# A Strassen product and an attention product side by side on TensorE: reading one unit's bank sums in two parts, and moving the normalisation by half a unit

### What does this kernel compute?

```python
deg = maximum((adj != 0).sum(-1), 1)[:, None]
dinv = rsqrt(deg)
pooled = (dinv * (adj + eye) * dinv) @ x + x
x1 = ln(x + relu(pooled @ W0 + b0))

sum_a = adj @ x1                                   # also for the second gate
attn_a = sigmoid(concat([sum_a, x1], 1) @ Wa.T + ba)
attn_b = sigmoid(concat([sum_a, x1], 1) @ Wb.T + bb)
h = x1 @ W_sa
scores = (h @ a_left)[:, None] + (h @ a_right)[None, :]
e = where(adj != 0, exp(-leaky_relu(scores, 0.01)), 0)
x_a = (e / (e.sum(1, keepdims=True) + 1e-5)) @ h
x_b = adj @ (x1 @ W_gcnb) + b_gcnb
out = ln(x1 + sigmoid(attn_a * x_a + attn_b * x_b))
```

### What was edited?

The read of the four banks is split: banks 0 and 1 (M5, M2) are copied and summed under semaphores of their own (`low_m52`, `sums_52`), banks 2 and 3 (M6, M7) later (`low_m67`, `sums_67`). M3 and M4 of the next unit wait for the first alone, M1 for the second. Each byte difference is signalled by itself. ScalarE makes the first exponential chunk of the next unit ahead of the copies and of `high_chunk(s, 3)`; its `norm` of a unit comes in the next step, behind that chunk. VectorE's `attend` and `statistics` come one chunk later. Before the first unit, the last forms and differences are made ahead of the clamp of `slb`, which waits for GpSimd; units 0 and 1 get an order of their own, with the differences, `middle(1)` and the sums of unit 1 earlier, and TensorE's M1 and M6 ahead of its first chunk. In the last unit TensorE finishes row tile 0 before tile 1, and each tile is attended, normalised and stored by itself. No arithmetic is added or left out.

```diff
--- before.py
+++ after.py
...
-            def low_all(u):
+            def low_m52(u):
+                gate(act, S["prod_done"], u * NPROD + 6, "passed_act")
+                gate(act, S["mid_read"], u * 2 + 1, "passed_act")
+                act.copy(lc[:, 0:2, :], ps[:, 0:2, P + 2:2 * P + 4]).then_inc(S["low_m52"], 1)
+            def low_m67(u):
                 gate(act, S["prod_done"], u * NPROD + NPROD, "passed_act")
                 gate(act, S["mid_read"], u * 2 + 2, "passed_act")
-                act.copy(lc[:, 0:2, :], ps[:, 0:2, P + 2:2 * P + 4])
-                act.copy(lc[:, 2:4, 0:P], ps[:, 2:4, P:2 * P]).then_inc(S["low_all"], 1)
-            def act_step(s, m, nth, first=False, second=False):
+                act.copy(lc[:, 2:4, 0:P], ps[:, 2:4, P:2 * P]).then_inc(S["low_m67"], 1)
+            def act_step(s, m, nth, ramp=False, second=False):
                 n = 1 - m
-                if not first:
-                    low_all(s)
-                high_chunk(s, 3, first)
                 exp_chunk(s + 1, n, 0, nth)
+                if not ramp:
+                    low_m52(s)
+                    norm(s - 2, second)
+                high_chunk(s, 3)
+                if not ramp:
+                    low_m67(s)
                 gates(s, m)
                 exp_chunk(s + 1, n, 1)
                 high_chunk(s + 1, 0)
-                if not first:
-                    sigmoid(s - 1)
                 low_m34(s + 1)
-                gated(s, m, first)
                 exp_chunk(s + 1, n, 2)
                 high_chunk(s + 1, 1)
+                sigmoid(s - 1)
+                gated(s, m)
                 low_m1(s + 1)
-                if not first:
-                    norm(s - 1, second)
                 exp_chunk(s + 1, n, 3)
                 high_chunk(s + 1, 2)
...
+            act_step(1, 1, 2, ramp=True)
+            act_step(2, 0, 2, second=True)
             with act.Fori(1, NPAN // 2 - 1) as k:
                 act_step(k * 2 + 1, 1, k + 2)
                 act_step(k * 2 + 2, 0, k + 2)
-            low_all(NPAN - 1)
+            low_m52(NPAN - 1)
+            norm(NPAN - 3)
             high_chunk(NPAN - 1, 3)
+            low_m67(NPAN - 1)
             gates(NPAN - 1, 1)
             sigmoid(NPAN - 2)
             gated(NPAN - 1, 1)
             norm(NPAN - 2)
-            sigmoid(NPAN - 1)
-            norm(NPAN - 1)
+            for e in range(2):
+                act.wait_ge(S["attend_done"], NPAN + e)
+                act.activation(sg[:, e, :], sg[:, e, :], ACT.Tanh, scale=sc[:, HINVA]).then_inc(S["sigmoid_ready"], 1)
+                act.wait_ge(S["yshift_ready"], NPAN + e)
+                if e == 0:
+                    act.wait_ge(out_sent, 16 * (NPAN - 1))
+                c, b = RS2.start + e, SH2.start + e
+                act.activation(ot[:, e, :], sg[:, e, :], ACT.Identity, scale=sc1[:, c:c + 1], bias=sc1[:, b:b + 1]
+                               ).then_inc(S["out_ready"], 1)
...
             g_sums(dve, NP - 1)
             dve.tensor_scalar(nsb[:], ex[:, :, 3], -(1 - SLOPE), None, ALU.mult).then_inc(S["slb_ready"], 1)
+            forms_lo(NP - 1)
+            for op in DIFF_ORDER:
+                difference(0, op, NP - 2, NP).then_inc(S["diff_ready"], 1)
             for m in range(2):
                 dve.wait_ge(slb_in[m], 16)
             dve.wait_ge(S["nmax_ready"], 1)
             dve.tensor_scalar(slb[:], slb[:], sc[:, NMAX], None, ALU.min).then_inc(S["slb_ready"], 1)
-            forms_lo(NP - 1)
-            for op in range(NDIFF):
...
-            def all_differences(u, slot):
+            def some_differences(u, slot, ops):
                 gate(dve, S["prod_done"], u * NPROD, "passed_dve")
-                for op in range(NDIFF):
-                    d_ = difference(slot, op)
-                d_.then_inc(S["diff_ready"], 1)
+                for op in ops:
+                    difference(slot, op).then_inc(S["diff_ready"], 1)
             def middle(u):
...
-            def combine(u, first=False):
+            def sums_52(u, first=False):
                 wq = w[:].rearrange("p e (h c) -> p (e h) c", c=P)
-                gate(dve, S["low_all"], u + 1, "passed_dve")
-                st.then(dve.tensor_tensor(s52[:], ps[:, 0:2, 0:P + 2], lc[:, 0:2, :], ALU.add))
-                dve.tensor_tensor(s67[:], ps[:, 2:4, 0:P], lc[:, 2:4, 0:P], ALU.add).then_inc(S["acc_read"], 1)
+                gate(dve, S["low_m52"], u + 1, "passed_dve")
+                dve.tensor_tensor(s52[:], ps[:, 0:2, 0:P + 2], lc[:, 0:2, :], ALU.add).then_inc(S["m52_read"], 1)
                 if not first:
                     gate(dve, S["gated_ready"], u, "passed_dve")
-                st.sync()
+                gate(dve, S["m52_read"], u + 1, "passed_dve")
                 for e, c in ((0, 0), (1, P)):
                     e_ = dve.tensor_tensor(two(EXT, 2)[:, e, :], s52[:, e, c:c + 2], m34[:, e, c:c + 2], ALU.add)
                 e_.then_inc(S["ext_ready"], 1)
                 st.then(dve.tensor_tensor(wq[:, 1:3, :], halves(s52), halves(m34), ALU.add))
-                gate(dve, S["acc_read"], u + 1, "passed_dve")
+            def sums_67(u):
+                wq = w[:].rearrange("p e (h c) -> p (e h) c", c=P)
+                gate(dve, S["low_m67"], u + 1, "passed_dve")
+                dve.tensor_tensor(s67[:], ps[:, 2:4, 0:P], lc[:, 2:4, 0:P], ALU.add).then_inc(S["m67_read"], 1)
+                gate(dve, S["m67_read"], u + 1, "passed_dve")
                 st.then(dve.tensor_tensor(s67[:], s67[:], t134[:].unsqueeze(1).broadcast_to([P, 2, P]), ALU.add))
                 st.sync()
                 dve.tensor_tensor(wq[:, 0:4:3, :], s67[:], wq[:, 1:3, :], ALU.subtract).then_inc(S["comb_ready"], 1)
...
+            def attend_tile(s, m, e):
+                one = lambda part: sc1[:, part.start + e:part.start + e + 1]
+                h = ps[:, 4 + 2 * m + e, :]
+                dve.wait_ge(S["tile_done"], e + 1)
+                st.then(dve.tensor_tensor(one(D2), h[:, D:HC], epsr[:, s * 2 + e:s * 2 + e + 1], ALU.add))
+                st.sync()
+                st.then(dve.reciprocal(one(RE2), one(D2)))
+                dve.wait_ge(S["gated_ready"], s + 1)
+                st.sync()
+                st.then(dve.scalar_tensor_tensor(out=one(CE), in0=one(RE2), scalar=KAPPA * EDGE_VAL / 2,
+                                                 in1=two(ATT[m], 2)[:, 0, e:e + 1], op0=ALU.mult, op1=ALU.mult))
+                if e == 0:
+                    dve.wait_ge(S["out_ready"], s)
+                st.sync()
+                dve.scalar_tensor_tensor(out=sg[:, e, :], in0=h[:, 0:D], scalar=one(CE), in1=wb[:, e, :],
+                                         op0=ALU.mult, op1=ALU.add).then_inc(S["attend_done"], 1)
+                dve.wait_ge(S["sigmoid_ready"], s + e + 1)
+                dve.wait_ge(x1r_in, s * 16 + 16)
+                st.then(dve.scalar_tensor_tensor(out=sg[:, e, :], in0=sg[:, e, :], scalar=0.5, in1=x1r[:, e, :],
+                                                 op0=ALU.mult, op1=ALU.add))
+                st.sync()
+                st.then(dve.bn_stats(two(BN2, 6)[:, e, :], sg[:, e, :]))
+                st.sync()
+                st.then(dve.bn_aggr(two(MV2, 2)[:, e, :], two(BN2, 6)[:, e, :]))
+                st.sync()
+                dve.tensor_scalar(one(VE2), two(MV2, 2)[:, e, 1:2], EPS, None, ALU.add).then_inc(S["ystat_ready"], 1)
             def dve_step(s, m, nth, second=False):
                 n = 1 - m
-                combine(s)
-                low_chunk(s, 3)
+                if not second:
+                    sums_52(s)
+                    low_chunk(s, 3)
+                    sums_67(s)
+                else:
+                    low_chunk(s, 3)
                 gate(dve, panel_in[n], nth * 16, "passed_dve")
-                all_differences(s + 1, n)
+                some_differences(s + 1, n, DIFF_ORDER)
                 mask_chunk(s + 1, n, 0)
-                attend(s - 1, n, second)
                 low_chunk(s + 1, 0)
                 mask_chunk(s + 1, n, 1)
                 middle(s + 1)
-                statistics(s - 1)
+                attend(s - 1, n, second)
                 low_chunk(s + 1, 1)
                 mask_chunk(s + 1, n, 2)
                 middle_m1(s + 1)
+                statistics(s - 1)
                 low_chunk(s + 1, 2)
                 mask_chunk(s + 1, n, 3)
             middle(0)
+            middle_m1(0)
             row_factors()
-            middle_m1(0)
-            mask_chunk(0, 0, 0)
             for i in range(2):
                 dve.wait_ge(h_out[i], 16 * (T - 2) // 2)
-            combine(0, first=True)
+            sums_52(0, first=True)
+            mask_chunk(0, 0, 0)
+            sums_67(0)
+            dve.wait_ge(panel_in[1], 16)
+            some_differences(1, 1, DIFF_ORDER[0:2])
+            low_chunk(0, 0)
             mask_chunk(0, 0, 1)
-            low_chunk(0, 0)
```

(140 more changed lines are left out.)

### What does the profiler show before the change?

One profiled execution on the slowest core, in us unless ns is written; L12 is line 12 of the kernel. 1 busy time (PEld: TensorE's weight loads), 2 busy tenths in 40 slices (PEclk: granted clock), 3 DMA queues, 4 the chain that ended last, 5 costly groups with the idle time before them and its releaser, 6 DMA issues.

```text
span 941.2 us, 20334 instructions
## 1 busy us (share of the span) xinstructions
PE 871.1 (93%) x7573; PEld 760.5 (81%) x7573; DVE 656.1 (70%) x1140; ACT 586.5 (62%) x1244; POOL 195.7 (21%) x216
## 2 busy tenths in 40 slices
PE   8979999999999978699998999999889989899895
PEld 6757888888888857588877888788778878788784
DVE  5776556556555558786877976976977967868774
ACT  4744565555555246975775776766757756756752
POOL 1023333334243211012201201111021021022011
PEclk9989999999999988799999999999999999999998
DMA  9859899999996350111020120120120120110001
GB/s 318 308 207 367 309 351 331 358 354 310 344 361 215 122 198 12 51 52 45 31 74 23 50 73 22 50 72 22 50 72 22 50 72 11 61 49 23 24 23 34
DMA packets 67674, 130.02 MB, mean 138 GB/s; under 512 B 6528, under 2 KB 30112, under 8 KB 63136
## 3 DMA queue, kind: packets, MB, share of 16 engines
q1 hardware_dynamic: 58688, 120.87, 36.7%
q10 hardware_dynamic: 8928, 8.38, 2.7%
HBM read 99.87 MB, written 29.36 MB: 137 GB/s over the span
## 4 chain that ended last, share of the span: by engine, by line
PE 32%; DVE 22%; ACT 17%; issue 16%; POOL 6%; DMA 3%; SPq 1%; ACTq 1%; DVEq 1%; POOLq 0%
PE ps L1228 21%; DVE ec L1035 10%; ACT ec L624 9%; ACT em L633 5%; PE ps L1263 5%; DVE dd L898 4%; POOL sc L453 4%; PE ps L1316 3%; PE ps L1362 3%; DMA strip<-in_adj_dram 2%; POOL sc L457 2%; DMA xs<-in_x_dram 1%; DVE sg L1112 1%; DVE sc L1116 1%; PE ps L1248 1%
## 5 line engine op out<-in xcount | busy, mean ns | idle before, releaser
L1362 PE MATMUL ps<-fb,em 128*128 128x257 f16 x3072 | 347.7, 273 | 0.6 <-DVE em L1042 0.6
L1362 PEld LDWEIGHTS ps<-fb,em 128*128 128x128 f16 x3072 | 300.5, 98 | 38.2 <-issue 0.9
L1228 PE MATMUL ps<-y,codes 128*128 128x257 f16 x2048 | 240.5, 275 | 3.3 <-DVE y L801 3.3
L1042 DVE SCALAR_TENSOR_TENSOR em<-ec,em 128x2048 f16<-128x2048 f32 x64 | 161.6, 2525 | 112.0 <-ACT em L633 111.7
L1228 PEld LDWEIGHTS ps<-y,codes 128*128 128x128 fp8e4 x2048 | 201.7, 99 | 31.5 <-DVE y L801 3.7
L624 ACT ACTIVATE ec<-slb,nsb 128x256 f32<-128x256 f32 x512 | 210.9, 495 | 2.9 <-DVE slb L1003 2.9
L633 ACT ACTIVATE em<-ec 128x2048 f16<-128x2048 f32 x64 | 121.9, 1905 | 82.5 <-DVE ec L1035 82.5
L1035 DVE SCALAR_TENSOR_TENSOR ec<-ec,pan 128x2048 f32<-128x2048 f32 x64 | 146.1, 2283 | 1.1 <-ACT ec L624 1.1
L1316 PE MATMUL ps<-fa,pan 128*128 128x260 f16 x512 | 67.8, 296 | 34.6 <-DVE s L1072 28.8
L1316 PEld LDWEIGHTS ps<-fa,pan 128*128 128x128 fp8e4 x512 | 52.9, 105 | 48.3 <-issue 32.1
L1316 PE MATMUL ps<-zz,dd 128*128 128x256 f16 x768 | 89.8, 273 | 0.1
(11 more groups left out here) (135 smaller groups left out, 828.8 us busy)
## 6 DMA issues: line engine op xcount, KB each, us to landing
strip<-in_adj_dram SPq DMA_DIRECT2D x128, 512.0 KB, 6.7
a_scratch<-codes SPq DMA_DIRECT2D x16, 1024.0 KB, 9.2
pan<-a_scratch SPq DMA_DIRECT2D x16, 1024.0 KB, 4.8
x_scratch<-x ACTq DMA_DIRECT2D x32, 128.0 KB, 5.3
x1r<-x_scratch SPq DMA_DIRECT2D x16, 256.0 KB, 2.7
out_dram<-ot SPq DMA_DIRECT2D x16, 256.0 KB, 2.2
h_scratch<-hst ACTq DMA_DIRECT2D x30, 136.0 KB, 5.2
fb<-h_scratch SPq DMA_DIRECT2D x3, 1088.0 KB, 8.9
```

Of the source, the lines that this page charges most:

```text
L1042: dve.scalar_tensor_tensor(out=em[:, c, 1], in0=ec[:, c % ER], scalar=MU / EDGE_VAL, in1=em[:, c, 0], op0=ALU.mult, op1=ALU.subtract).then ...
L1228: mm = pe.matmul(ACC(n), codes[:, qq % SLOTS, h, jb, e * P:(e + 1) * P].bitcast(F8), y[:, jb, part, 0:YC], start=(jb == 0 and part == 0), ...
L1362: mm = pe.matmul(PH(2 * m + e)[:, 0:HC], em[:, c, e_part, i, e * P:(e + 1) * P], fb[:, jb, h_part, 0:HC], start=(jb == 0 and e_part + h_pa ...
```

### How fast was the old version?

| what | before |
| --- | --- |
| median of three runs | 943.5 us |
| profiled execution | 943.04 us, span 941.2 us |
| TensorE matmuls | 871.1 us busy, 93%, 7573 instructions |
| VectorE | 656.1 us busy, 70% |
| ScalarE | 586.5 us busy, 62% |
| GpSimd | 195.7 us busy, 21% |
| mean granted TensorE clock | 0.971 of full |

### What was predicted before the run?

The prediction took TensorE to set the pace after the change, at 33.7 us a unit. From 943.5 us it took 32 for the units, 4 for the ramp and 1 for the tail, giving 906.5 us, range 897 to 920.

### Did it help?

The edit saved 3.3% of the run time.

The kernel after took 912.73 us (median of four runs, 910.9 to 913.95) against 943.96 us before, a ratio of 0.967 with an interval from 0.9649 to 0.9691. The profiled execution's span fell from 941.2 to 911.0 us, 30.2 us less.

A forecast was written before the change was run, and what follows sets the result against it.

The forecast's parts named there:

- the 28.8 us that TensorE waited for the four banks: TensorE's M3 and M4: 13 waits for the read of all four banks, called mostly the missing 3 us of a unit.
- the split read: Bank sums in two parts: M3 and M4 wait for the first two banks alone; no separate size given.
- the filled 4.23 us of ScalarE: ScalarE's row: first exponential chunk fills the gap before the last mask; part of VectorE's loop losing some 4 us.
- the normalisation half a unit later finds its shift ready: ScalarE's normalisation, moved later, no longer waits for GpSimd; the wait before it was 6.03 us.
- 33.7: Repeated units: predicted time of a unit in us, with TensorE setting the pace, 2.6 us less.
- the prediction had it at 32.7 us: VectorE's loop in a unit: loses some 4 us, to about 32.7 us, a little under TensorE's 33.4.
- 32 were predicted for the units: Repeated units: 2.6 us less in each of some 12.5 units of the slow loop, 32 us.
- The ramp: Start of the stage: forms not waiting for the clamp and the filled middle-sums wait, counted as 4 us.
- the tail: End of the kernel: one tile behind TensorE saves 2 us, early need of the last low half takes about 1 back.
- the forms ahead of the clamp: Ramp: the forms no longer wait for the clamp; part of the 4 us counted there.
- the filled wait for the middle sums: Ramp: TensorE's 7.8 us wait for unit 1's middle sums can be filled; part of the 4 us counted there.
- the 2 us of the prediction: Tail: one tile instead of two left behind TensorE's work saves 2 us.

### Why was the prediction right, and which step of it failed?

The prediction was 906.5 us, with a range from 897 to 920; measured were 912.73 us.

**The main cause.** The kernel became 31 us faster because ScalarE's normalisation no longer held up a loop of three engines for 6 us in each unit (2.1 us are left). What set the pace of a unit before was a loop of VectorE, ScalarE and GpSimd, and it ran through the place where ScalarE stood 6.03 us in front of the normalisation. It could not make the next exponentials and the next high half until GpSimd had the shift; VectorE waited 6.45 us for that high half; all of VectorE's later work moved back with it, the next unit's statistics too, from which GpSimd makes its shift, and so the loop closed; and the sums of the banks, last in VectorE's row, came so late that TensorE idled 1.1 to 2.9 us in each of the last 12 units. Moving the normalisation alone, with nothing else of the change, took the kernel from 942.75 to 909.27 us and a unit from 36.4 to 33.45 us, with TensorE busy without a gap. The prediction named this chain in the right order.

**TensorE's wait was a consequence.** The prediction called the 28.8 us that TensorE waited for the four banks "mostly" the missing time of the unit, and gave credit to the split read also. The wait was that long, but the cure was not the split: with the normalisation moved alone, M3 and M4 were held for all four banks still and lost nothing in the repeated units; and with M3 and M4 held for all four banks in the changed kernel it took 915.38 us, a ratio to the kernel before of 0.9707 against 0.967.

**The exponential chunk ahead.** The prediction counted the filled 4.23 us of ScalarE as part of what shortens the loop. By itself it shortens nothing there: alone on the kernel before, it left the unit at 36.35 us, with the 6.03 us wait as long as ever. What it gave, 3.8 us, came in the first two units.

**The step that failed** is "the normalisation half a unit later finds its shift ready". It did not: it waited 2.1 us in each unit, 24.7 us in 12 of them. The change moves the statistics by a chunk as well. In one unit of the trace after they ended at 741.61 us, ScalarE came to the normalisation at 744.58 us, 3.0 us later, and GpSimd's power and shift, which took 4.8 us, ended at 746.42. As the last high half is behind it in ScalarE's row, that half began at 747.69 although its mask had ended at 746.06, and VectorE idled 2.63 us. So the unit took 34.35 us and not 33.7, and it was still this loop that set the pace (the prediction had it at 32.7 us) and not TensorE, which waited 8.6 us in 12 units for the middle sums that VectorE makes. With the high half ahead of the normalisation, and nothing else altered, the unit was 33.45 us and the kernel took 898.65 us. Where the normalisation was moved alone, the statistics ended 18 us before it was reached in the next step and no wait was left in the repeated units.

**The sum.** Between M2 of unit 2 and M2 of unit 15 the change gave 23.4 us where 32 were predicted for the units. The unit was mis-sized: at 33.7 us each these 13 would have given 31.4 us, at the measured 34.3 they gave 8 us less. The ramp (all up to M2 of unit 2) gave 5.6 us for 4, and the tail (all from M2 of unit 15 on) 1.2 for 1. Against the kernel with the normalisation moved alone, the whole change saved 5.8 us in the ramp and 1.3 us in the tail and lost 11.1 us in the 13 units to the repeated wait, so its span was 911.0 us against 907.0.

**The ramp.** That 5.6 us lie near the 4 is in part luck. The prediction counted the forms ahead of the clamp and the filled wait for the middle sums; but the exponential chunk ahead, alone on the kernel before, already brought M2 of unit 2 3.8 us forward and shortened that wait from 7.8 to 4.8 us. How the 5.6 us divide between it, the forms and the earlier sums of unit 1 was not tried.

**The tail.** It came out nearly as the prediction put it, term by term. Two rows of the trace after:

```profile
889.21 13.37 PE L1439 MATMUL ps<-fb,em 128*128 128x257 f16 x120 [0.61 <-DVE em L1078]
...
902.53 0.43 DVE L1183 SCALAR_TENSOR_TENSOR sg<-sg,x1r 128x256 f32<-128x256 f32 x1 [2.95 <-DMA x1r<-x_scratch]
```

TensorE's last matmul ended 32.6 us behind the start of M2 of unit 15 instead of 31.85, with a stop of 0.61 us for the last low half; from there to the end it took 8.4 us instead of 10.4, the 2 us of the prediction. More was held back by VectorE's wait of 2.95 us for the last unit's input rows, which are loaded only once the normalisation before it is done: with M3 and M4 held for all four banks, where TensorE ended 5 us later and the wait was over by then, only 6.8 us were left behind TensorE.

### What carries over to other kernels?

When the busiest engine waits for another at the same place in every round, follow the chain back from that other engine until it closes on itself: the place to change is the longest wait inside that loop, and splitting the last hand-over did little here. An operation that waits for a small result of a slow helper must stand behind everything in its engine's row that does not need that result; and when both the producer and the consumer of the result are moved, the distance between them has to be counted again.

### What did the runs show of the hardware?

GpSimd's power on 2 columns took 0.70 us in the tail and 2.63 us beside VectorE, in the kernels before and after alike. In one unit of the kernel after (its low half at 741.56 us) it started 0.23 us after VectorE's low half and ended 0.57 us after that half's end; the two shifts took 1.80 us, and ended 0.36 us after the mask that ran beside them (in the tail: 0.50 us). The Trainium skill, page "SBUF — State Buffer", section "Who interferes with whom", says that a VectorE instruction with two SBUF inputs contends with a GpSimd instruction that reads SBUF, and calls what they share, a pair of ports, an exclusive lock. The trace agrees: the low half and the mask each read two tiles, and each of these GpSimd steps ended some tenths of a microsecond behind the one that had started before it. It also goes the other way: before, the low half beside GpSimd's bias took 3.37 instead of 2.29 us, and after, with the bias beside the five differences, those took 4.17 instead of 3.09 us. The cost of 1.08 us only changed its place.

A gap in TensorE's work costs more than itself at times. Before, the 32 matmuls behind a wait of 2.75 us took 5.25 us at a mean granted clock of 0.69, between the lower level (1.2 GHz) and the full one (2.4 GHz); behind another of 2.70 us they took 3.71 us at 1.00. The rows of these two and of the wait between them, and the windows of the first and the last (length, then busy us of PE, PEld, DVE, ACT, POOL, granted clock, DMA share, GB/s):

```profile
808.66 5.25 PE L1316 MATMUL ps<-fa,pan 128*128 128x260 f16 x32 [2.75 <-DVE s L1072]
...
845.02 3.71 PE L1316 MATMUL ps<-fa,pan 128*128 128x260 f16 x32 [1.21 <-DVE s L1072]
...
881.33 3.71 PE L1316 MATMUL ps<-fa,pan 128*128 128x260 f16 x32 [2.70 <-DVE s L1072]
```

```profile
808.60:813.80 5.20, 5.14 (x33) 3.98 (x34) 4.93 (x6) 5.20 (x13) 1.27 (x1) 0.69 0.64 227
```

```profile
881.00:884.90 3.90, 3.57 (x33) 3.18 (x34) 3.62 (x6) 3.90 (x8) 1.27 (x1) 1.00 0.02 4
```

In the loop of before that loss lay in TensorE's slack, since the other engines set the 36.4 us of a unit: behind the slow 5.25 us the next wait was only 1.21 us.
